# First mixture-of-experts layer: one more step of lag in dispatch, and the first batch's combination summed slot tile by slot tile in four banks

### What does this kernel compute?

```python
logits = jnp.einsum('bnd,esd->bnes', x, se)
dispatch = jax.nn.softmax(logits, axis=1)                                  # over the tokens
combine = jax.nn.softmax(logits.reshape(B, N, -1), axis=-1)                # over the slots
slots = jnp.einsum('bnd,bnes->besd', x, dispatch)
gate = jax.nn.gelu(jnp.einsum('besd,edf->besf', slots, Wg) + bg, approximate=False)
up = jnp.einsum('besd,edf->besf', slots, Wu) + bu
eout = jnp.einsum('besf,efo->beso', gate * up, Wd) + bd
return jnp.einsum('bns,bso->bno', combine, eout)
```

### What was edited?

In `dispatch0` the transposes run three steps behind the logits and the product with the tokens four; the dispatch weights have three buffers, so an exponential waits for the transposes of three steps before it instead of two. The logits, the turned weights, the sums and the slots keep two buffers each.

In `experts0` the combination of the first batch runs with the slot tile outside and the token tile inside: with each exponential, four products into four banks, that is the two of before and the two that held the experts' `up`. The later groups of 8 products are as before but go around the four banks, so a group waits for the addition four groups before it instead of two.

```diff
 def dispatch0(...):
-    L_T, L_M = 2, 3
+    L_T, L_M = 3, 4
-        DI = ph.sb("dispatch", [P, 2, T])
+        DI = ph.sb("dispatch", [P, 3, T])
...
         def turn(i, u):
             wait(nc.tensor, s_n, i * PER + u + 1)
             copied(nc.tensor, i * PER + u - 1)
             for n in range(NB):
-                last = nc.tensor.transpose(TB[u % 2][:, n, :], DI[:, u % 2, n * P:(n + 1) * P], ident[:, :])
+                last = nc.tensor.transpose(TB[u % 2][:, n, :], DI[:, (i * PER + u) % 3, n * P:(n + 1) * P], ident[:, :])
...
         def exps(i, u):
             wait(nc.scalar, s_mx, i * PER + u + 1)
             wait(nc.scalar, s_r, i * PER + u - 1)
-            wait(nc.scalar, s_T, i * PER + u - 1)
-            nc.scalar.activation(DI[:, u % 2, :], LG[u % 2][:, :], ACT.Exp, bias=nmax[:, u % 2, :],
+            wait(nc.scalar, s_T, i * PER + u - 2)
+            nc.scalar.activation(DI[:, (i * PER + u) % 3, :], LG[u % 2][:, :], ACT.Exp, bias=nmax[:, u % 2, :],
                                  accum_out=sums[:, u % 2, :]).then_inc(s_e, 1)
...
         def normalise(i, u):
             wait(nc.gpsimd, s_r, i * PER + u + 1)
-            nc.gpsimd.tensor_tensor(DI[:, u % 2, :], DI[:, u % 2, :], rsum[:, u % 2, :].broadcast_to([P, T]),
+            d = DI[:, (i * PER + u) % 3, :]
+            nc.gpsimd.tensor_tensor(d, d, rsum[:, u % 2, :].broadcast_to([P, T]),
                                     ALU.mult).then_inc(s_n, 1)
...
 def experts0(...):
         Y = [ph.ps(f"y{k}", [P, T]) for k in range(2)]
         MT, LOW = Y
+        Y += [u[:, :, :].rearrange("p k c -> p (k c)") for u in U]
...
+        def mix_first(pe):
+
+            wait(pe, s_o, E0)
+            wait(pe, s_one, 1)
+            wait(pe, s_low, B)
+            for k in range(ST):
+                wait(pe, s_ex, k + 1)
+                for u in range(NB):
+                    last = nc.tensor.matmul(Y[u][:, 0:D + 1], LT[:, k, u * P:(u + 1) * P], eout[:, k, 0, :],
+                                            start=(k == 0), stop=(k == ST - 1))
+                    if k == ST - 1:
+                        last.then_inc(s_y, 1)
+
         def mix(t):
             b, u = divmod(t, NB)
-            if t == 0:
-                wait(nc.tensor, s_o, E0)
-                wait(nc.tensor, s_one, 1)
-                wait(nc.tensor, s_low, B)
             wait(nc.tensor, s_ex, (b + 1) * ST)
-            wait(nc.tensor, s_ad, t - 1)
+            wait(nc.tensor, s_ad, t - 3)
             for k in range(ST):
-                last = nc.tensor.matmul(Y[t % 2][:, 0:D + 1], LT[:, b * ST + k, u * P:(u + 1) * P], eout[:, k, b, :],
+                last = nc.tensor.matmul(Y[t % 4][:, 0:D + 1], LT[:, b * ST + k, u * P:(u + 1) * P], eout[:, k, b, :],
                                         start=(k == 0), stop=(k == ST - 1))
...
         def add(t):
...
-            nc.vector.reciprocal(rsum[:, t % 4, :], Y[t % 2][:, D:D + 1]).then_inc(s_rc, 1)
+            nc.vector.reciprocal(rsum[:, t % 4, :], Y[t % 4][:, D:D + 1]).then_inc(s_rc, 1)
...
-                for t in range(NT):
+                mix_first(pe)
+                for t in range(NB, NT):
                     mix(t)
```

More of the change, by code:

```diff
@@ L1017, in add @@
                 wait(nc.vector, s_xn, NT)
-            nc.vector.reciprocal(rsum[:, t % 4, :], Y[t % 2][:, D:D + 1]).then_inc(s_rc, 1)
+            nc.vector.reciprocal(rsum[:, t % 4, :], Y[t % 4][:, D:D + 1]).then_inc(s_rc, 1)
             wait(nc.vector, s_rc, t + 1)
             x = x_nat[:, t, :]
-            nc.vector.scalar_tensor_tensor(out=x, in0=Y[t % 2][:, 0:D], scalar=rsum[:, t % 4, :], in1=x,
+            nc.vector.scalar_tensor_tensor(out=x, in0=Y[t % 4][:, 0:D], scalar=rsum[:, t % 4, :], in1=x,
                                            op0=ALU.mult, op1=ALU.add).then_inc(s_ad, 1)
```

### What did one profiled run look like?

How to read it: one execution, slowest core, us unless ns; L and a number is a source line. 1 busy time by engine, 2 the same in 40 slices (tenths; PEclk the granted TensorE clock), 3 DMA queues, 4 the chain that set the end, 5 groups by cost and what they waited for, 6 DMA issues and landing times. The chain is left out here.

```text
span 900.5 us, 24425 instructions
## 1 busy us (share of the span) xinstructions
PE 777.3 (86%) x10098; PEld 527.5 (59%) x10098; DVE 567.6 (63%) x1317; ACT 434.1 (48%) x848; POOL 182.1 (20%) x207
## 2 busy tenths in 40 slices
PE   6889999995589989987797999999999962899975
PEld 5668888874456668777365333433434432577755
DVE  4576676665366656974466878888888738333323
ACT  1534434342457653282356266666666642344431
POOL 1000000000034453000333000000000002577750
PEclk9899999998799999999889599999999985799998
DMA  8100000000030003302000000000000106111115
GB/s 211 22 3 4 4 3 5 3 4 3 18 101 1 1 1 97 115 1 59 13 1 7 1 4 3 3 3 3 3 3 3 37 1 195 47 49 47 49 33 140
DMA packets 40378, 29.22 MB, mean 32 GB/s; under 512 B 11146, under 2 KB 38642, under 8 KB 40046
## 3 DMA queue, kind: packets, MB, share of 16 engines
q1 hardware_dynamic: 34178, 21.37, 8.8%
q0 software_dynamic: 2496, 4.66, 2.0%
q10 hardware_dynamic: 3596, 1.63, 0.7%
HBM read 23.19 MB, written 4.65 MB: 31 GB/s over the span
## 5 line engine op out<-in xcount | busy, mean ns | idle before, releaser
L1506 DVE TENSOR_REDUCE a_negmax<-a_rowscores 128x1 f32<-128x512 f32 x256 | 163.3, 683 | 19.1 <-PE a_rowscores L1412 11.6
L1595 ACT ACTIVATE a_probs<-a_scoresT 128x1024 f32<-128x1024 f32 x128 | 131.1, 1025 | 81.1 <-PE a_scoresT L1432 81.0
L453 PE MATMUL a_proj<-xT,w_qkv 128*64 128x128 f32 x1536 | 105.5, 283 | 9.1 <-DVE a_q L552 6.1
L453 PEld LDWEIGHTS a_proj<-xT,w_qkv 128*64 128x64 f32 x1536 | 84.4, 139 | 19.4 <-DVE a_q L552 6.6
L1412 PE MATMUL a_rowscores<-ksT,qsT 24*128 24x512 f32 x256 | 81.2, 533 | 3.7 <-DVE a_negmax L1506 1.1
L1432 PE MATMUL a_scoresT<-bias,fold 96*32 96x512 bf16 x1024 | 80.9, 394 | 0.0
L1449 PE MATMUL a_outT<-a_probs,a_vz 128*32 128x256 f32 (+1 forms) x896 | 75.3, 414 | 0.3 <-ACT a_probs L1595 0.3
L1423 PE MATMUL a_scoresT<-qsT,ksT 26*128 26x512 f32 x256 | 65.7, 508 | 0.0
L585 ACT ACTIVATE a_v<-a_proj,bqkv 128x128 f32<-128x128 f32 x128 | 36.6, 372 | 50.3 <-PE a_proj L453 50.3
L604 POOL TENSOR_TENSOR a_probs<-a_probs,a_rsum 128x512 f32<-128x512 f32 x16 | 16.4, 1048 | 182.1 <-DVE a_rsum L532 182.1
L1423 PEld LDWEIGHTS a_scoresT<-qsT,ksT 26*128 26x128 f32 x256 | 24.2, 186 | 45.4 <-issue 42.3
(11 more groups left out here) (323 smaller groups left out, 1569.5 us busy)
## 6 DMA issues: line engine op xcount, KB each, us to landing
wg<-in_L_ffn_Wg_dram SPq DMA_DIRECT2D x16, 128.0 KB, 2.1
wu<-in_L_ffn_Wu_dram SPq DMA_DIRECT2D x16, 128.0 KB, 2.3
wd<-in_L_ffn_Wd_dram SPq DMA_DIRECT2D x16, 128.0 KB, 2.3
w_qkv<-in_L_attn_w_qkv_dram SPq DMA_DIRECT2D x12, 128.0 KB, 4.4
bias<-in_att_bias_dram SPq DMA_DIRECT2D x1, 1536.0 KB, 8.8
e_wgu<-in_L_ffn_w_gate_dram SPq DMA_DIRECT2D x8, 176.0 KB, 3.1
e_wgu<-in_L_ffn_w_up_dram SPq DMA_DIRECT2D x8, 176.0 KB, 3.1
x_nat<-in_L_attn_x_dram SPq DMA_DIRECT2D x4, 256.0 KB, 4.0
```

The lines of the kernel that those rows point to most:

```text
L453: last = nc.tensor.matmul(PJ[f % 2][rows[half], j, :], w[:, c, k // 3 * 4 + j, :], xT[:, t0:t0 + P], start=True, stop=True)
L1506: nc.vector.tensor_reduce(neg[:, n % 2, w // 2, h:h + 1], slot("max", i)[:, :], AX.X, ALU.max, negate=True).then_inc(release("max", i), 1)
L1595: nc.scalar.activation(PR[:, J % 3, 2 * p:2 * p + 2, :], S2[U % 2][:, :, :], ACT.Exp).then_inc(s_e, 1)
```

### How long did it take before?

| what | value |
|---|---|
| time, median of 3 | 903.35 us |
| profiled execution, its own time | 902.29 us |
| its span in the trace | 900.5 us |
| TensorE busy (PE) | 777.3 us, 86% |
| VectorE busy (DVE) | 567.6 us, 63% |
| ScalarE busy (ACT) | 434.1 us, 48% |
| GpSimd busy (POOL) | 182.1 us, 20% |
| mean granted TensorE clock | 0.927 |

### What was predicted before the run?

TensorE was taken to bound both changed stages. Dispatch was to save 6.4 us and the combination 3.6, together 10.0 of 903.35, giving 893.3 us; range 890.8 to 897.2, chance of faster 0.95.

### Did it help?

New time over old: 0.9954, so close to no change.

The kernel after takes 899.23 us (median of 18 executions, 891.52 to 903.28), the kernel before 903.34 us in the same comparison (18 executions, 898.92 to 904.74). The ratio is 0.9954, 95% interval 0.9935 to 0.9973: faster by 0.46%, or 4.1 us (2.4 to 5.9), where 10.0 us were forecast. The executions of the kernel after lie 12 us apart, those of the kernel before 6 us.

What follows compares the result with a forecast made beforehand.

Steps and rivals of the forecast that it cites:

- none of it overlapped by anything else: Whole kernel: the 10.0 us saved in dispatch and combination count fully, as each stage is followed by one needing all of it.
- the wait for GpSimd: Dispatch's steady part: TensorE's transposes wait 5.2 us in 14 steps for GpSimd's product; one more step of lag removes it.
- the drain: End of dispatch: transposes wait another 1.24 us; one more step of work left behind the last logits removes that too.
- the other engines have room for a step some 7% shorter: Dispatch: VectorE, ScalarE and GpSimd can follow a step some 7% shorter, so the 5.2 us go.
- The rival named for slower: Dispatch: logits wait about 0.4 us in each of 32 steps for ScalarE's last bank read; about 908.8 us, chance slower 0.02.
- 2.2 us for the earlier start: Combination: TensorE starts when the experts' last output is ready, at 387.35 instead of 389.62, saving 2.2 us.
- The slow clock at its start: Combination's first groups: a surplus of about 1.8 us follows the long idle time and should mostly go with it.
- VectorE holding later groups: Combination: VectorE, adding from about 394.5 with lowering between, holds later groups back by perhaps 0.4 us.

### Why was the prediction right in direction and too large by more than half?

The change was forecast to save 10.0 us, to 893.3 us, and saved 4.1 us (2.4 to 5.9; ratio 0.9954, 0.9935 to 0.9973), to 899.23 us, above the 897.2 us at which its range ended. The forecast took the stages that the change does not touch as unchanged ("none of it overlapped by anything else"), and this is the step that failed most. Below, "the preparation" is the stretch behind the combination and its norm, up to the second layer's attention; "useless transposes" are transposes of the identity on TensorE whose result nobody reads, put into its waits to keep it busy; "us at half clock" is 2 x (1 - mean granted clock) x length.

**Main cause: TensorE's half clock takes back more than a third of what the changed stages save.** The changed stages do become faster. With useless transposes in five waits, one trace of the kernel before and one of the kernel after have the same clock: 0.934 over the span, 1.00 from dispatch to the combination, 0.84 in the preparation. In this pair dispatch is 4.9 us shorter, the combination starts 2.2 us earlier behind the experts and takes 0.6 us longer: 6.5 us in all. Everything behind is the same to 0.1 us (the preparation 79.3 us in both). Two kernels with the one or the other part alone, also at one clock in dispatch, give the same 4.9 us there (86.6 and 81.7 us). So 6.5 us are saved at an equal clock, and 4.1 us in the medians. Of the 5.9 us that are missing from the 10.0, 1.5 are dispatch's, 0.2 those of VectorE's additions, and 4.2 are left for the clock: it was to give back 1.8 and took 2.4 instead.

The executions of the kernel after have more half clock: 145 us in the median, against 138 in the 18 of the kernel before that were measured beside the kernels with one part alone. Over the 18 of the kernel after, the span rises by 0.50 us for each us at half clock (correlation 0.79), over those 18 of the kernel before by 0.37 (0.77). So the 7 us more cost about 3 us, as an estimate, which with the 4.1 us makes about 7. The two pairs of kernels with useless transposes, equal in both but for the change, agree: the medians differ by 2.8 us, with 111 us at half clock after and 103 before (five waits filled), and by 2.0 us, with 123 and 111 (two waits filled); at 0.4 us for each us these make 5.9 and 6.8 us. The fit is rough: in two other sets of the kernel before the slope was 0.29 (19 executions, correlation 0.71) and 0.02 (11 executions, 0.05).

In the profiled executions without useless transposes the loss sits in the preparation, which grew from 81.3 to 86.1 us. It was not the other engines: VectorE was busy 49.70 us in both, GpSimd 23.8, ScalarE 41; only TensorE's granted clock fell, from 0.81 to 0.76. All ten traces:

| granted clock in the preparation | length, us | kernel |
|---|---|---|
| 0.90 | 75.9 | before, with useless transposes in two of TensorE's waits there |
| 0.84 | 79.3 | before, with useless transposes in five waits |
| 0.84 | 79.3 | after, with useless transposes in five waits |
| 0.82 | 82.6 | after, with useless transposes in two waits |
| 0.81 | 81.3 | before |
| 0.81 | 81.4 | the combination's part alone |
| 0.81 | 81.4 | after, with the stages behind the combination 1.3 us later |
| 0.79 | 82.0 | dispatch's part alone |
| 0.79 | 82.0 | after, with the stages behind the combination 5.1 us later |
| 0.76 | 86.1 | after |

The length goes with the clock, but for the row of 82.6 us, which is of that kernel's slowest execution. The 86.1 us are one trace of one of the slower executions, so how much of the loss of the median lies in this stage is not shown. With 44 useless transposes behind the combination and nothing else, the kernel after took 892.96 us instead of 899.23; but the kernel before gained even more by them (903.85 to 894.92 us). So they show what the slow clock costs in both kernels, and not why the kernel after has more of it.

The Trainium skill, "TensorE: Matmul & The Clock Gate", section "What's actually happening", describes a gate with a full and a half rate of 2.4 and 1.2 GHz that activity releases, and says that the number of slow products varies between runs of one kernel. The traces agree: in the kernel after the granted clock was 0.50 over the first 3.3 us of the combination and 1.00 over its other 27.6, two products there (four records of the trace) took 1.23 us at first and 0.61 later, and the mean clock of its 18 executions ran from 0.914 to 0.926.

**Why more half clock after the change than before?** In part, it seems, because of when the stages behind start. With 5.1 us of useless work at the end of the combination, right before the unchanged idle time, the kernel after took 900.40 us, ratio 0.9975 (0.9955 to 0.9996), where 1.0010 was due if the moment did not matter; the preparation of its trace took 82.0 us. A delay of 1.3 us gave 897.89 us with a preparation of 81.4 us, but that median alone is compatible with both. This speaks for the moment. It does not exclude that the added work itself acts on the clock, and which moments are good and whether an execution meets one cannot be told from these runs.

**Dispatch: the wait for GpSimd goes, forecast at 5.2 us in the steady part and 1.24 at the drain; the stage gained 4.9, not 6.4.** The wait went, as did GpSimd's place on the path. The term that failed is the drain: it was to give 1.24 us and cost 0.7. From the last logits to the experts it takes 8.5 us instead of 7.8, as the extra step of lag leaves one more step of work there, and that work is longer than the wait it fills. Up to the last logits the stage became 5.5 us shorter (78.8 to 73.3 us, in the kernels with one part alone), near the 5.2 forecast, but not in the way forecast: 1.9 us came in the first seven steps, for which nothing was counted, and 3.6 in the other 24. There a step without a wait takes 2.19 us. Before, two steps of four were longer, by 0.6 to 0.8 us, though the recorded wait was 0.38, and four took 10.16 us. Now one of four is long and they take 9.57 us, not the 8.76 of four quick ones. So "the other engines have room for a step some 7% shorter" held in busy time (ScalarE 14.7 of 20 us) and not in order: ScalarE copies every fourth set of turned weights, and does so behind the exponential and the kept logits of newer steps. The turned weights were ready at about 289.1 and the copy began at 291.21. TensorE now waits 0.54 us for it, 7 times, 3.8 us in all. The rival named for slower, the logits waiting for ScalarE's last read of a bank, did not come in the steady part; the wait came at another of ScalarE's reads.

**Combination: 2.2 us for the earlier start was right** (57.5 to 55.3 us from the first expert to the first product, in every run with this part).

**The slow clock at its start, 1.8 us, was forecast to go with the long wait; it did so in most traces and not surely.** It is worth 1.6 us (30.2 us in the kernel before, 28.6 with transposes in its waits). The three traces with the old order and nothing in the long wait all have it. Of the six with the new order, one of them with 8 transposes in the wait, only that of the kernel after has it, with 1.28 us of idling just ahead: 31.0 us at a mean clock of 0.95. With the combination's part alone the clock was 1.00 and the stage 29.4 us, behind the same 1.28 us. So the length of the wait just ahead does not decide it.

**VectorE holding later groups, 0.4 us:** at full clock the combination takes 29.1 us in the new order and 28.6 in the old one, so 0.6 us (28.55 to 29.11). Right in kind, nearly in size.

By itself the combination's part was not told apart from no change (901.50 us, ratio 0.9987, 0.9961 to 1.0013), and dispatch's part alone gave the whole gain (899.24 us, 0.9952), although the combination's part is 1.6 us shorter at an equal clock and 3.3 us in its own trace.

What stays open: how often each of these places meets the half clock over many executions, since each kernel has one trace, and why the kernel after has more of it, which it had in all three comparisons with the kernel before. No pair of medians was taken at the same clock.

### What carries over to other kernels?

A change that shortens a stage by some us also moves everything behind it against TensorE's clock, and where a stage behind is bound by TensorE with pauses, that can take back a good part of the gain. The range of such a forecast has to hold this: here 6.5 us at an equal clock stand against 4.1, 2.8 and 2.0 us in three pairs of medians. Look for the pauses of TensorE first: 44 useless transposes in two waits gave the kernel before 8.9 us, more than twice what this change gave it. Count a lag's extra step at the drain as work and not only as cover for a wait. And before a lag is lengthened, look at the order of each in-order engine, not only at its busy time: what it does late in a step becomes the next wait.

### What did the runs show of the hardware that was not expected?

- The same kernel took 891.52 to 903.28 us in 18 executions on one core, with mean granted clocks of 0.914 to 0.926.
- TensorE can stay at half clock while it is busy nearly all the time: in the kernel after, from 420 to 440 us of the span, it was busy 18.21 of 20 us at a mean clock of 0.57.

```profile
420.00:440.00 20.00, 18.21 (x47) 8.67 (x46) 3.10 (x4) 6.49 (x13) 5.70 (x10) 0.57 0.13 28
```

- Filling TensorE's waits with useless transposes of the identity gave the kernel before 8.9 us with 44 of them in two waits (903.85 to 894.92 us), and 10.5 us with five waits filled (903.65 to 893.13 us).
